# Three feed-forwards unrolled with a two-turn-ahead norm, and GpSimd clears for two cross-attentions

## What was changed

In the cross-attentions GpSimd clears two buffers that VectorE cleared: the rows of the stacked keys and, in the first, all stacked queries. The loads of the first wait for two small clears and those of the second for none; the uses of the cleared buffers wait for GpSimd. The feed-forwards are unrolled in full. Transposes of the next turn stand between the two products, statistics and norm run two turns ahead in twice the buffers, VectorE instead of ScalarE copies the transposed tile, and ScalarE has Gelu alone. The last bias is added on VectorE rather than by a product. In the ternary stage the squares are added in halves before the sums of TensorE, and statistics and the first two norms stand ahead of the quantizing of the weights, on GpSimd also ahead of its all-reduce.

```diff
-            n_first, n_clear = 7, 8
+            n_first, n_values, n_clear, n_rows = 2, 5, 6, 2
...
-            n_first = n_clear = 1
+            n_first = n_values = n_clear = 0
+            n_rows = 1
...
-                sp.wait_ge(cleared, n_first)
                 if small:
+                    sp.wait_ge(cleared, n_first)
...
                     if small:
+                        sp.wait_ge(pool_cleared, 1)
                         stack_batch(0, 0, jobs, None)
                     else:
...
                 source(0)
                 pool.wait_ge(q_copied, 1)
                 if small:
+                    nc.gpsimd.memset(QS[:, :, :, :, :].bitcast(F32), 0.0).then_inc(pool_cleared, 1)
+                    pool.wait_ge(pool_cleared, 1)
                     pool.wait_ge(high_made, 3)
                     source(1)
                     pool.wait_ge(q_copied, 2)
-                else:
+                nc.gpsimd.memset(KS[MAX_AT:P, :, :, :].bitcast(F32), 1.0).then_inc(pool_cleared, 1)
+                pool.wait_ge(pool_cleared, n_rows)
+                if not small:
                     nc.gpsimd.tensor_tensor(r.X[:, :, :], r.X[:, :, :], r.A[:, :, :], ALU.add).then_inc(residuals_summed, 1)
                     pool.wait_ge(residuals_summed, 1)
                 step(0, 0, False)
...
-                act.wait_ge(cleared, n_first)
+                if small:
+                    act.wait_ge(loaded, 16 * n_load)
...
                     if u == 0:
+                        if small:
+                            act.wait_ge(cleared, n_values)
                         for pair in range(2):
...
-                pe.wait_ge(cleared, n_clear)
+                if small:
+                    pe.wait_ge(cleared, n_clear)
+                pe.wait_ge(pool_cleared, n_rows)
                 bias_rows()
                 score(0, 0, 0, 0, 0)
                 step(0, 0, False)
...
                 if small:
-                    clear.link(nc.vector.memset(KS[MAX_AT:P, :, :, :].bitcast(F32), 1.0))
-                    clear.link(nc.vector.memset(QS[:, :, :, :, :].bitcast(F32), 0.0))
                     clear.link(nc.vector.memset(wo[:, :, :], 0.0))
                     clear.link(nc.vector.memset(bias[:, :], 0.0))
...
                     clear.link(nc.vector.tensor_copy(bo[0:1, :], psO[0:1, 0, 0:C]))
-                else:
-                    clear.link(nc.vector.memset(KS[MAX_AT:P, :, :, :].bitcast(F32), 1.0))
...
+                dve.wait_ge(pool_cleared, 1)
                 place_maxima(0, 0)
...
-        b2 = sb("b2", [1, C])
+        b2 = sb("b2", [P, C])
         column = sb("column", [P, 2])
         sign = sb("sign", [P, 2, F0])
         size = sb("size", [P, 2, 3])
-        z = sb("z", [P, TI, C])
+        z = sb("z", [P, 2, TI, C])
         zz = sb("zz", [P, TI, C])
-        ss = sb("ss", [P, 3, TI])
-        hn = sb("hn", [C, TW])
+        ss = sb("ss", [P, 2, 3, TI])
+        hn = sb("hn", [C, 2, TW])
...
-        norm = Norm(nc, ctx, f"{name}_norm")
+        norm = [Norm(nc, ctx, f"{name}_norm{half}") for half in range(2)]
         psT = ps("psT", [P, TW])
         psU = ps("psU", [P, FB, TW])
-        psY = ps("psY", [P, TI, C])
+        psY = ps("psY", [P, 2, TI, C])
         psQ = ps("psQ", [P, BANK])
...
-                    sp.dma_start(b2[:, :], w["b2"]).then_inc(loaded, 16)
+                    sp.dma_start(b2[:, :], w["b2"].partition_broadcast(P)).then_inc(loaded, 16)
...
-
-                    x = src[:, bass.ds(i * TI, TI), :]
-                    norm.statistics(order, r, x)
-                    if not first:
-                        dve.wait_ge(turned, i)
+
...
+                def statistics(i):
+
+                    norm[i % 2].statistics(order, r, src[:, tiles(i), :])
+
+                def normalize(i):
+
+                    if i >= 2:
+                        dve.wait_ge(turned, i - 1)
+                    ins = norm[i % 2].apply(dve, i // 2, z[:, i % 2, :, :], src[:, tiles(i), :])
                     if not ternary:
-                        norm.apply(dve, i, z, x).then_inc(z_ready, 1)
+                        ins.then_inc(z_ready, 1)
                         return
-                    order.link(norm.apply(dve, i, z, x))
+                    order.link(ins)
                     for t in range(TI):
...
+
+                def scale_normalized(i):
+
+                    dve.wait_ge(ss_ready, i + 1)
                     dve.wait_ge(rr_ready, i + 1)
...
                     ins.then_inc(z_ready, 1)
...
+                def keep_turned(i):
+
+                    dve.wait_ge(turned, i + 1)
+                    if i >= 2:
+                        dve.wait_ge(up, (i - 1) * FB)
+                    if ternary:
+                        ins = nc.vector.tensor_copy(hn[:, i % 2, :], psT[:, :])
+                    else:
+                        ins = nc.vector.tensor_scalar(hn[:, i % 2, :], psT[:, :], column[:, 0:1], column[:, 1:2],
+                                                      ALU.mult, ALU.add)
+                    ins.then_inc(hn_ready, 1)
+
                 def squares(i):
 
-                    for f in range(FB):
-                        dve.wait_ge(gelued, i * FB + f + 1)
-                        nc.vector.tensor_mul(sq[:, f, :], hT[:, f, :], hT[:, f, :]).then_inc(squared, 1)
...
+                    for half in range(2):
+                        fs = slice(half * HB, half * HB + HB)
+                        dve.wait_ge(gelued, i * FB + (half + 1) * HB)
+                        if half == 0 and i > 0:
+                            dve.wait_ge(sumsq, i)
+                        nc.vector.tensor_mul(sq[:, fs, :], hT[:, fs, :], hT[:, fs, :]).then_inc(squared, 1)
+                    dve.wait_ge(squared, 2 * i + 2)
+                    nc.vector.tensor_add(sq[:, 0:HB, :], sq[:, 0:HB, :], sq[:, HB:FB, :]).then_inc(pooled, 1)
+
+                def keep_sums(i):
+
+                    dve.wait_ge(sumsq, i + 1)
+                    if i > 0:
+                        dve.wait_ge(r2_ready, i)
+                    nc.vector.tensor_copy(s2[:, 0, :], psQ[:, 0:TI]).then_inc(s2_ready, 1)
...
+                def add_terms(i):
+
+                    if i > 0:
+                        dve.wait_ge(outed, i)
+                    order.link(nc.vector.tensor_add(total[:, :, :], terms[0][:, tiles(i), :], terms[1][:, tiles(i), :]))
+                    order.link(nc.vector.tensor_add(total[:, :, :], total[:, :, :],
+                                                    b2[:, :].unsqueeze(1).to_broadcast([P, TI, C])))
...
+                def output(i):
+
...
                     if ternary:
...
-                            ins = nc.vector.tensor_scalar(total[:, t, :], psY[:, t, :], s2[:, 2, t:t + 1], None, ALU.mult)
...
-                    dve.wait_ge(down, i + 1)
-                    nc.vector.tensor_add(dest[:, tiles, :], psY[:, :, :], so_far).then_inc(outed, 1)
-
-                head(0, True)
-                with dve.Fori(0, NI - 1) as i:
-                    order.turn(i)
+                        ins = nc.vector.tensor_add(dest[:, tiles(i), :], total[:, :, :], terms[0][:, tiles(i), :])
+                    else:
+                        ins = nc.vector.tensor_add(dest[:, tiles(i), :], psY[:, i % 2, :, :], total[:, :, :])
+                    ins.then_inc(outed, 1)
+
+                statistics(0)
+                statistics(1)
+                dve.wait_ge(loaded, 16 * n_load)
+                for i in range(2):
+                    normalize(i)
+                if ternary:
+                    quantize_weights()
+                    for i in range(2):
+                        scale_normalized(i)
+                keep_turned(0)
+                for i in range(NI + 1):
                     if ternary:
-                        squares(i)
-                    head(i + 1, False)
-                    tail(i)
-                    order.done()
-                order.turn(NI - 1)
-                if ternary:
-                    squares(NI - 1)
-                tail(NI - 1)
+                        if i > 0:
+                            keep_sums(i - 1)
+                        if i + 2 < NI:
+                            statistics(i + 2)
+                            normalize(i + 2)
+                        if i < NI:
+                            squares(i)
+                        if i + 1 < NI:
+                            keep_turned(i + 1)
+                        if i > 0:
+                            output(i - 1)
+                        if i + 2 < NI:
+                            scale_normalized(i + 2)
+                    else:
+                        if i + 2 < NI:
+                            statistics(i + 2)
+                        if i > 0:
+                            output(i - 1)
+                        if i + 1 < NI:
+                            keep_turned(i + 1)
+                        if i + 2 < NI:
+                            normalize(i + 2)
+                        if i < NI:
```

(133 more changed lines are left out.)

7 lines of the change are left out of this document (2 added, 5 removed).

## What the kernel has to compute

```python
def _ternary_linear(x, w):
    alpha = jnp.mean(jnp.abs(w))
    w_q = jnp.sign(w) * (jnp.abs(w) > 0.5 * alpha)      # in value
    rms = jnp.sqrt(jnp.sum(x * x, -1, keepdims=True)) / jnp.sqrt(d)
    return jnp.einsum('bsd,fd->bsf', x / (rms + 1e-8), w_q)
# first feed-forward (128 -> 512 -> 128), on the layer-normed x
x = x + _ternary_linear(gelu(_ternary_linear(_layernorm(x), w_up)), w_down)
# second and third (128 -> 512 -> 128), after a self- and a cross-attention
h = gelu(_ln(x_out, ln3_g, ln3_b) @ li2_w + li2_b)
x_out = x_out + h @ li3_w + li3_b
# cross-attention, 16 heads, per batch of 256 queries and 1601 keys
a = softmax(q @ k.T * scale); o = a @ v
```

## Where the time went without the edit

| what | value |
|---|---|
| time, median of 3 runs | 5709.03 us (5705.13 to 5713.48) |
| the profiled execution: time, span | 5701.58 us, 5699.7 us |
| share of the span: TensorE, VectorE, ScalarE, GpSimd | 84%, 67%, 49%, 34% |
| ternary feed-forward, first weight load to last output | 2105.9 to 2280.6 us |
| second feed-forward, the same | 3050.6 to 3160.3 us |
| third feed-forward, last output | 5475.3 us |
| TensorE in one turn: 4 transposes; 8 passes up; 32 passes down; 32 passes for sums (ternary) | 0.66; 3.69; 3.84; 3.63 us |
| the bias product after each tile of the second and third, as seen in a turn | 4 x 0.42 us |
| passes up in the first turn (granted clock low) | 6.24 to 6.72 us |
| from the end of the passes up to the start of the passes down | 0.78 us |
| VectorE operations on 4 x 128 columns: statistics and aggregate; normalize; sum of squares; scale; add of 512 columns | 1.40; 1.11; 1.15; 0.88; 0.69 us |
| GpSimd: root of a norm; one divisor | 1.3; 2.8 us |
| partition all-reduce of the ternary stage: idle time of GpSimd before, and until its next operation | 11.4; 15.2 us |

### One profiled run, no edit

One profiled execution on the slowest core, in us unless ns is written; L12 is line 12 of the kernel. 1 busy time (PEld: TensorE's weight loads), 2 busy tenths in 40 slices (PEclk: granted clock), 3 DMA queues, 4 the chain that ended last, 5 costly groups with the idle time before them and its releaser, 6 DMA issues. The chain is left out here.

```text
span 5699.7 us, 115909 instructions
## 1 busy us (share of the span) xinstructions
PE 4800.4 (84%) x39915; PEld 3002.5 (53%) x39915; DVE 3798.2 (67%) x8078; ACT 2764.8 (49%) x3520; POOL 1918.3 (34%) x1366
## 2 busy tenths in 40 slices
PE   5995999999999977339997299999999999999762
PEld 4663555555555545226665155555565565556431
DVE  5775787877777754756673566666666666666347
ACT  3441555555555542215554145555555555555435
POOL 1220000000000003324452246665666666665410
PEclk9996999999999987559998589999999999999886
DMA  1211313121121200447670134443443443444100
GB/s 59 62 46 41 74 38 73 38 66 46 51 61 37 71 5 0 93 96 171 159 175 4 26 98 104 103 104 99 102 102 100 103 103 103 103 104 100 28 4 15
DMA packets 318124, 423.18 MB, mean 74 GB/s; under 512 B 95109, under 2 KB 196362, under 8 KB 315530
## 3 DMA queue, kind: packets, MB, share of 16 engines
q1 hardware_dynamic: 316298, 409.38, 29.4%
q10 hardware_dynamic: 1280, 6.56, 0.5%
HBM read 160.55 MB, written 97.80 MB: 45 GB/s over the span
## 5 line engine op out<-in xcount | busy, mean ns | idle before, releaser
L1807 DVE TENSOR_REDUCE c_maxima<-c_psA 128x1 f32<-128x512 f32 (+1 forms) x3328 | 2075.7, 664 | 717.7 <-PE c_psA L1581 669.1
L1446 ACT ACTIVATE YT<-c_psS 128x1024 f32<-128x1024 f32 (+1 forms) x1664 | 1634.2, 1022 | 1293.7 <-PE c_psS L1607 640.0
L1581 PE MATMUL c_psA<-c_KS,c_QS 96*128 96x512 f32 (+1 forms) x4096 | 1251.6, 393 | 116.9 <-DVE c_KP L1784 51.8
L1362 POOL TENSOR_TENSOR c_sums<-c_sums,YT 128x1024 f32<-128x1024 f32 x448 | 1064.1, 2375 | 93.7 <-POOL c_sums L1362 77.4
L1581 PEld LDWEIGHTS c_psA<-c_KS,c_QS 96*128 96x128 f32 x4096 | 662.4, 191 | 542.7 <-issue 259.8
L1624 PE MATMUL c_psO<-YT,XO 128*32 128x256 f32 (+1 forms) x9984 | 770.3, 389 | 2.2 <-ACT YT L1446 1.8
L1611 PE MATMUL c_psS<-c_QS,c_KS 98*128 98x256 f32 (+1 forms) x3328 | 506.0, 290 | 8.1 <-issue 6.4
L1607 PE MATMUL c_psS<-c_QS,c_KS 98*128 98x512 f32 (+1 forms) x1664 | 495.4, 410 | 7.3 <-issue 7.0
L1611 PEld LDWEIGHTS c_psS<-c_QS,c_KS 98*128 98x128 f32 (+1 forms) x3328 | 443.7, 186 | 85.2 <-issue 41.4
L1624 PEld LDWEIGHTS c_psO<-YT,XO 128*32 128x32 f32 (+1 forms) x9984 | 234.4, 108 | 352.2 <-issue 240.8
L879 DVE TENSOR_REDUCE a_neg_max<-a_psA 128x2 f32<-128x512 f32 (+1 forms) x448 | 283.6, 685 | 114.2 <-PE a_psA L677 113.2
(11 more groups left out here) (285 smaller groups left out, 5910.2 us busy)
## 6 DMA issues: line engine op xcount, KB each, us to landing
c_KS<-c_KP SPq DMA_DIRECT2D x1536, 64.0 KB, 2.0
c_KS<-c_KP SPq DMA_DIRECT2D x768, 72.1 KB, 2.1
c_KS<-c_k_parts SPq DMA_DIRECT2D x48, 800.5 KB, 11.0
c_k_parts<-c_KP SPq DMA_DIRECT2D x16, 1601.0 KB
a_KS<-a_k_parts SPq DMA_DIRECT2D x48, 512.0 KB
a_QS<-a_q_parts SPq DMA_DIRECT2D x48, 512.0 KB
c_QS<-c_q_parts SPq DMA_DIRECT2D x192, 128.0 KB
c_q_parts<-c_QP SPq DMA_DIRECT2D x80, 256.0 KB
```

The lines of the kernel that those rows point to most:

```text
L1362: nc.gpsimd.tensor_tensor(sums[:, :, :], before, E[:, (k * KT + q) % ER, :, :], ALU.add).then_inc(added, 1)
L1446: nc.scalar.activation(E[0:n, (k * KT + kt) % ER, :, :], psS[0:n, (k * KT + kt) % SR, :, :], ACT.Exp, scale=scale).then_inc(exped, 1)
L1581: ins = mm(psA[:, slot, j * n:j * n + n], QS[0:MAX_AT, slot_q, g if small else 0, hh, qt * P:qt * P + P], KS[0:MAX_AT, slot_k, g if small ...
L1807: nc.vector.tensor_reduce(maxima[:, qt, heads[0]:heads[0] + len(heads), c], src, AX.X, ALU.max).then_inc(free[job[0]], 1)
```

## Timing with the edit

Faster: a run takes 2.7% less time than it did.

The changed kernel takes 5555.74 us (median of four runs, 5548.02 to 5561.39), the one before 5707.08 us (four runs). The ratio is 0.9733, with a 95% interval of 0.9718 to 0.9747: 151 us less. The profiled execution is the longest of the four, 5561.39 us with a span of 5559.7 us, so the two traces differ by only 140.0 us.

What follows compares the result with a forecast made beforehand. No engine is full where the change acts; stages are chains of waits on one core, so their losses are the kernel's. Cross-attentions 38, second and third feed-forward 62, ternary 43: 143 us, 5709 - 143 = 5566 us, range 5545 to 5596.

Steps and rivals of the forecast that it cites:

- the ternary term: Ternary feed-forward: VectorE limits the turn, 18.32 us down to 13.2; 8 x 5.1 = 41 us plus 2 at the start, 43.
- Second and third feed-forward: forecast 31 us each: Turn from 12.09 to 8.4 us, set by TensorE, transposes hidden; eight turns 29 us, earlier statistics 2; 62 us for both.
- the start: Start of the ternary feed-forward: may gain 9 us or lose some if GpSimd is held up around its all-reduce; counted 2.
- Cross-attentions: forecast 38 us: Starts of both cross-attentions: loads go out 25.5 and 12.5 us earlier without the long clears, GpSimd idle there; 38 us.
- The strongest case for a slower kernel: Unrolled code comes in too slowly, each of 24 turns costs 6 us more: 5815 us; slower by over 0.2%: 0.02.

## Afterwards

### Why the prediction was right, and where a step was off

The forecast was 5566 us with 5545 to 5596; measured were 5555.74. The direction, the order of the terms and the total held; the ternary term held by luck in part.

**Main cause.** Three feed-forwards lost waits between engines, and two of them the one-row bias product on TensorE: with the new feed-forwards alone the kernel took 5590.85 us, 114.6 us less than before, out of 151. Putting the transposes back behind the products cost 38 us, putting the bias product back also 38, both together 81. The clears alone took 31.6 us off (interval 24 to 43).

**Second and third feed-forward: forecast 31 us each, measured 32.7 and 32.9.** The step was that TensorE sets the turn at about 8.4 us once the transposes hide in the wait for Gelu. The trace has 8.06. The forecast named only the hiding of the transposes for it; two edits make up the gain of a turn, and nothing else in the unrolling does: putting the transposes back behind the passes down cost 1.7 us a turn, putting the one-row bias product back cost 2.4 us, and with both back the turn was 12.06 us, as long as in the loop of before (12.09). The bias was the larger. The table ahead of the forecast put it at four times 0.42 us, but without it the distance from the first pass down to what follows went from 6.01 us (3068.87 to 3074.88) to 3.67: the full passes beside it had been slower too (1.09 us for eight against 0.92).

**ScalarE with Gelu alone brought nothing.** With the copy of the transposed tile back on ScalarE the unrolled kernel took 5550.21 us. Its 48 table loads of 1.28 us in the loops of before looked like 62 us; they lay under the first pass up and under the passes down, and in the unrolled code they did not come back with the copy (3 loads in all). A kernel with 3 loads, but with transposes and bias product as before, had a turn of 12.06 us, against 12.09 with the loads.

**Ternary feed-forward: forecast 43 us, measured 43.8, by misses that cancelled.** The forecast set a turn of 18.32 us before against one of 13.2 us after, counted on VectorE. Both were too long. The 18.32 us are the first turn; from the first transposes to the last (2135.45 to 2260.39) seven turns took 124.9 us, 17.85 each. VectorE's turn is 11.73 us, and with a first one of 12.34 and two of 10.40 and 9.81 at the end, which have no norm left to make, seven take 79.5 us (its sums of squares, 2124.17 to 2203.64). The parts were added from rows of single operations, each with its full length, but operations that follow each other overlap: four sums of squares took 0.86 us (2120.92 to 2121.78) rather than 1.15, squares and their sum 3.6 us rather than 4.1, as one square over 1024 columns takes 1.23, and the small ones, counted as 0.5, added 0.1. Seven turns thus gained 45.5 us, where 36 were counted for as many. The other misses went the other way: the start and what is left of the first and last turn lost 1.6 us, where 7 were counted as gained. The first transposes came 3.8 us sooner behind the first load (25.7 against 29.6 us). But then GpSimd started the root of the third norm 7.22 us after its statistics were ready, and VectorE stood for 8.66 us once. Moving other norms or the all-reduce was not tried.

VectorE as the limit was right: TensorE waits for its sum, and with the copy taken off VectorE the turn was 11.13 us (2161.61 to 2172.74) and the stage fell from 131.7 to 128.1 us. What the forecast did not count is TensorE's clock. Before, it was granted 0.78 in these turns, and the passes up took 5.1 to 6.8 us where 3.69 were reckoned with. They lay on the chain, so some 1.5 to 3 us of each old turn were slow passes (an estimate, the difference of these rows). In the new turn, which VectorE sets, a turn with passes up of 5.33 us was as long as one with 3.68.

**Cross-attentions: forecast 38 us.** The step was that the loads go out without waiting for VectorE's long clears. At the starts of the two stages the trace has 26.1 us (first scores of the first) and 13.6 us (first load of the second), together 39.7. The forecast took GpSimd to be idle there; in the second it was adding residuals for 8.83 us, but both clears still end before their use (at 464.85 and 3143.88, first scores at 484.30 and 3175.67). In the whole time the clears alone gave 31.6 us, with an interval that includes 38. In the trace of that kernel 10.5 us go in the loop of the second cross-attention, whose length was 2119.2 to 2132.6 us in six traces with these clears and 2120.1 and 2122.2 us in two without; that the clears do it isn't shown.

**The strongest case for a slower kernel** was that unrolled code comes in too slowly and each of 24 turns costs 6 us more than before. No turn of the second and third shows it: 8.06 us against 8.4 reckoned and 12.09 before.

### What to carry to other kernels

In a chain over engines, look for what each engine can do in another's wait: 0.60 us of transposes moved into a wait of 0.87 us gave 1.7 us a turn, as it freed the copy behind them too. A product of one row is no small thing on the busiest engine: here 2.4 us of a turn of 10.5. And price loads, copies and clears by what starts late because of them, not by their busy time: 62 us of table loads were worth nothing that the turns show, and with a clear of 10.73 us taken from ahead of a DMA issue the loads went out 13.6 us earlier. Read the length of a turn from more than its first one, and look at TensorE's clock in the stage: in the ternary stage before, eight passes up took up to 6.8 us where they took 3.69 elsewhere.

### What the runs showed of the hardware beyond that

- Behind the partition all-reduce the next GpSimd operation started 7.03 us after its input was ready before and 7.22 us after, with no wait named; in all eight traces it was 7.0 to 7.7 us, and 0.19 us a turn later. Ahead of the all-reduce, in the changed kernel, stood 5.62 us with its input ready. The Trainium skill, "GPSIMD Engine Reference", section "2.1 Instruction dispatch", puts the first call of freshly loaded code at about 6 us with nothing visible in the profile; the 5.62 us come near it, but no trace names what fills them. In the kernel before, GpSimd had been idle for 11.37 us, and the all-reduce started 1.4 us after its input (2110.68 to 2112.11).
- GpSimd operations on four columns took longer while VectorE squared 1024 columns: 1.00 us at 2122.06 (0.35 in the five turns behind) and 1.86 us at 2123.14, against 0.19 us at 2091.12, beside a reduction on VectorE, and 1.01 us at 2091.40, with VectorE idle, for the same two lines.
- GpSimd clears as fast as VectorE: 10.77 and 10.73 us for 32x12808, 6.92 and 6.88 us for 128x8192.
